# A perceiver block on one core: spare products for TensorE at the start and in the last three iterations

## The diff under test

TensorE gets products whose result nothing reads. At the beginning there are 25 (`EARLY`): POOL first fills a new tile `blank`, 128x256 in bf16, with zeros, and TensorE waits for that (`W_blank`) and multiplies `blank` with itself into `o_ps`. In iterations 16, 17 and 18 the table `SPARE` says how many stand directly ahead of a step, ahead of its waits too: each loads the identity in bf16 as weights and takes 256 columns of w1 through it, again into `o_ps`. That is 37 in iteration 16, 63 in iteration 17 and 67 in iteration 18. Nothing is removed, and the other engines' orders stay, apart from POOL's new memset.

```diff
+EARLY = 25
+SPARE = {
+    (16, "B_xT", 0): 20, (16, "B_qkv", 0): 5, (16, "D_PV", 0): 4, (16, "D_yT", 0): 2, (16, "C_hT", 0): 6,
+    (17, "C_xT", 0): 32, (17, "D_PV", 0): 28, (17, "D_yT", 0): 2, (17, "D_pj", 0): 1,
+    (18, "C_xT", 0): 32, (18, "C_z", 0): 3, (18, "C_hT", 0): 28, (18, "C_y", 0): 4,
+}
...
+        blank = sb("blank", [P, D], BF16)
...
+            g.memset(blank[:, :], 0.0).then_inc(W_blank, 1)
             g.memset(halfneg[:, :], -0.5).then_inc(W_set, 1)
...
+            pe.wait_ge(W_blank, 1)
+            for n in range(EARLY):
+                mm(o_ps[:, 0:D], blank[:, 0:P], blank[:, :], start=True, stop=True)
             pe.wait_ge(L_tab, 16)
             h_tr(0, xb("P_h"))
...
                 for i, step in order:
                     k = step[0]
                     i1 = i - 1
+                    if isinstance(i, int):
+                        for n in range(SPARE.get((i, k, 0) if len(step) == 1 else (i, k, step[1]), 0)):
+                            mm(o_ps[:, 0:D], identb[:, :], w13T[0][:, 0, 0:D], start=True, stop=True)
```

More of the change, by code:

```diff
@@ L455, in perceiver @@
         W_set = sig("W_set")
-        W_tr, W_warm = sig("W_tr"), sig("W_warm")
+        W_tr, W_warm, W_blank = sig("W_tr"), sig("W_warm"), sig("W_blank")
         W_hi = sig("W_hi")
```

## The program it belongs to

```
x = x + xattn(layernorm(x), ctx, mask, ...)   # 16 heads over 257 context rows, gated
x = x + attn(layernorm(x), w_qkv, w_proj)     # causal self-attention in 32 rows, 4 kv heads, ternary weights
x = x + ffn(layernorm(x), w1, w2, w3)         # silu(q(x) w1) * (q(x) w3), quantised again, times w2
```

## Where the time went without the edit

| | |
|---|---|
| median of three runs | 593.45 us (590.78 to 594.42) |
| the profiled execution | 593.49 us, of it span 591.3 us |
| PE busy | 525.6 us, 89% |
| DVE busy | 448.9 us, 76% |
| ACT busy | 424.2 us, 72% |
| POOL busy | 323.9 us, 55% |
| mean granted clock of TensorE | 0.958 |

### Profiler output for the unedited kernel

The page is one execution under the profiler, slowest core; times in us unless marked ns, Lnnn a source line. Parts: engine busy times, 40 slices in busy tenths (PEclk is TensorE's granted clock), DMA queues, the critical chain, the costliest instruction groups (busy, mean ns, idle before and its releaser), DMA issues. The chain is left out here.

```text
span 591.3 us, 22164 instructions
## 1 busy us (share of the span) xinstructions
PE 525.6 (89%) x6950; PEld 437.1 (74%) x6950; DVE 448.9 (76%) x1389; ACT 424.2 (72%) x1208; POOL 323.9 (55%) x489
## 2 busy tenths in 40 slices
PE   5898989999999999999999999999999999975633
PEld 4686878787887878887887878887877878853422
DVE  2566585978878787878878787878788687789564
ACT  4987888787868777787868777786878777853221
POOL 4242848475655648475655657485655647364410
PEclk9999999999999999999999999999999999996565
DMA  7542503214132232314132332314132303000000
GB/s 249 172 111 76 157 2 112 75 34 97 43 99 54 77 74 63 84 31 115 27 90 54 84 69 70 75 36 118 25 85 53 101 16 99 20 25 7 21 9 9
DMA packets 42748, 41.60 MB, mean 70 GB/s; under 512 B 16080, under 2 KB 33488, under 8 KB 42704
## 3 DMA queue, kind: packets, MB, share of 16 engines
q1 hardware_dynamic: 42704, 41.03, 25.9%
HBM read 38.26 MB, written 2.75 MB: 69 GB/s over the span
## 5 line engine op out<-in xcount | busy, mean ns | idle before, releaser
L883 ACT ACTIVATE pr<-sm,nb 128x257 f32<-128x257 f32 x256 | 129.0, 508 | 8.4 <-DVE nb L1122 7.5
L667 POOL TENSOR_TENSOR cTl<-cx,cTh 128x516 fp32r<-128x516 f32 x64 | 85.9, 1342 | 75.9 <-ACT cTh L779 75.9
L1122 DVE CUSTOM_DVE_ANT_0 sm<-x_ps,mbias 128x257 f32<-128x257 f32 x256 | 99.9, 421 | 27.4 <-PE x_ps L1423 24.0
L1433 PE MATMUL x_ps<-tab,pr 128*128 128x128 f32 x512 | 71.6, 274 | 0.7 <-DVE o L1153 0.4
L779 ACT ACTIVATE pt<-x_ps 128x512 f32<-128x512 f32 x112 | 64.9, 594 | 10.2 <-PE x_ps L1433 6.9
L779 ACT ACTIVATE kk<-x_ps 128x257 f32<-128x257 f32 x128 | 49.2, 387 | 29.5 <-PE x_ps L1320 29.5
L1320 PE MATMUL x_ps<-cTh,wkTh 128*128 128x258 f32 x256 | 60.2, 317 | 0.4 <-ACT pt L779 0.3
L1433 PEld LDWEIGHTS x_ps<-tab,pr 128*128 128x128 f32 x512 | 57.2, 141 | 4.4 <-issue 2.0
L676 POOL TENSOR_TENSOR sr<-sv,halfneg 128x20 f32<-128x20 f32 x16 | 56.7, 3543 | 1.3
L1320 PE MATMUL x_ps<-wvTh,cTh 128*128 128x256 f32 x256 | 56.8, 303 | 0.2
L1423 PE MATMUL x_ps<-kk,qbd 32*64 32x257 f32 x1024 | 44.3, 400 | 10.6 <-POOL qbd L688 5.8
(11 more groups left out here) (188 smaller groups left out, 1340.7 us busy)
## 6 DMA issues: line engine op xcount, KB each, us to landing
cx<-in_ctx SPq DMA_DIRECT2D x64, 258.0 KB, 3.7
mbias<-mask_bias SPq DMA_DIRECT2D x64, 128.5 KB, 3.3
xq<-in_x SPq DMA_DIRECT2D x16, 128.0 KB, 2.1
xr<-in_x SPq DMA_DIRECT2D x16, 128.0 KB, 2.5
vx<-end_values SPq DMA_DIRECT2D x64, 32.0 KB, 2.0
vr<-self_values SPq DMA_DIRECT2D x64, 32.0 KB, 1.8
out<-yo SPq DMA_DIRECT2D x16, 128.0 KB, 2.2
fraw<-in_L_ffn_w SPq DMA_DIRECT2D x2, 704.0 KB, 4.7
```

What stands on the lines that cost most here:

```text
L667: g.tensor_tensor(cxbuf(cT[1], b)[:, :, :], cx[:, b % BT, :, :], cxbuf(cT[0], b)[:, :, :].bitcast(F32), ALU.subtract).then_inc(A_ctl, 1)
L883: sc.activation(pr[:, b % 2, gr, :], sm[:, b % 2, gr, :], ACT.Exp, bias=nb[:, n:n + 1], scale=-1.0, accum_out=st[:, 0, b, gr:gr + 1]).then ...
L1122: v.tensor_tensor_reduce(out=sm[:, b % 2, gr, :], in0=xb(f"S{b}", gr)[:, 0:LK], in1=mbias[:, b, :], scale=1.0, scalar=0.1 * NEG, op0=ALU.a ...
L1433: last = tr(xb(f"PT{b}{c}")[:, gr * P:(gr + 1) * P], pr[:, b % 2, gr, c * P:(c + 1) * P], ident)
```

## Measured

Faster: a run takes 0.63% less time than it did.

| | before | after |
|---|---|---|
| median of ten runs each, taken together | 591.88 us (590.78 to 594.42) | 588.66 us (587.11 to 589.85) |
| ratio, 95% interval | | 0.9937 (0.9923 to 0.9951) |
| the profiled execution | 593.49 us, span 591.3 | 588.98 us, span 586.8 |
| PE busy | 525.6 us | 542.5 us |
| DVE / ACT / POOL busy | 448.9 / 424.2 / 323.9 us | 447.2 / 424.1 / 325.0 us |

The change takes 3.2 us, 0.63% of the time: less than the 1% that a measurement of this kernel tells from no change by single runs, and certain by ten. The predicted 588.1 us is 0.6 off, within 586.0 to 591.0. The saving behind that time was forecast as 5.4 us and is 3.2. Of these 2.2 us, 1.6 are the basis: the profiled execution of before, 593.49, lies that much above the median of ten runs of the same kernel.

What follows compares the result with a forecast made beforehand. It took TensorE at half clock on the last three iterations' chain, and at the start, as the bound. From 593.49 us, 1.2 (start) + 5.5 (tail) - 1.3 (clock falls) = 5.4 saved gave 588.1 us, range 586.0 to 591.0.

Steps and rivals of the forecast that it cites:

- The bound: Last three iterations: one chain of engines taking turns, where a PE step counts in full and runs at half speed.
- the price of a spare product: Any spare product on TensorE: 0.108 us at full clock, 0.217 at half.
- C_y at 569.65: Iteration 17, second half: C_y could start about 569.65 instead of 570.64 us, -1.0.
- The page's rule: Tail: slow clock priced as throttled time times a half, worth 25 us, giving 568 us; rival 5, chance 0.01.
- The start, -1.2: First transposes and K products: 25 early products give full clock from about 6.6 us; -1.2 us, bounds 0 and -1.3.
- Rival 2: Start: nothing won, as zeros may not raise the clock or it falls awaiting converted weights; 589.3 us, chance 0.14.
- Iteration 16, -0.95: From C_hT on PE is on the path: C_hT 0.82 to 0.51, C_y 1.48 to 0.83; -0.95 us.
- B_xT, B_qkv and D_PV gain nothing: Iteration 16 ahead of C_hT: no gain, since DVE does softmax and quantising beside these steps.
- Iterations 17 and 18: Full clock on PE's chain steps: -1.5 and -1.65 us in the halves of iteration 17, -1.4 in iteration 18.
- the 1.3 set aside: Uncertain pauses ahead of D_PV (17) and the last C_hT: clock falls as likely as not, costing 1.65 and 0.95, half taken.
- Rival 3: Tail: spare products at half clock overrun their pauses and delay real ones; +6.1, 599.6 us, chance 0.05.
- The sum: Whole kernel: 1.2 at the start plus 5.5 in the tail less 1.3 saves 5.4 us, giving 588.1 us.

Runs made afterwards that it cites:

- hold_fill: The change plus 20 products in pauses up to the first scores, and larger groups in the tail's pauses; 585.50 us, 0.9865 of the kernel before.
- tail_long: The change without its short groups of 1 to 6 in the tail, the 25 and the five large groups kept; 589.06 us, 0.9945 of the kernel before.
- tail_double: The change with its five long tail groups doubled to 40, 64, 56, 64 and 56; 592.23 us, 0.9995 of the kernel before.
- after_again: The changed kernel itself run once more, nothing altered; 587.44 us, 0.9920 of the kernel before.
- start_only: The change with only the 25 early products and no groups in iterations 16 to 18; 592.82 us, 1.0009 of the kernel before.
- tail_half: The change with its five long tail groups halved to 10, 16, 14, 16 and 14; 589.43 us, 0.9932 of the kernel before.
- start_hold: The 25 early products plus 6, 6 and 8 ahead of the first query products and two score steps, no tail groups; 591.26 us, 0.9985 of the kernel before.
- before_again: The kernel before, unchanged, in one further profiled run; 590.76 us.
- tail_only: The change without the 25 early products and their wait, tail groups kept; 589.52 us, 0.9943 of the kernel before.
- hold_fill_again: The kernel hold_fill run once more beside the changed kernel on one chip; 585.50 us, 0.9885 of the kernel before.

## Afterwards

### Why the prediction held, and which of its steps did not

**The bound.** Right. Slow PE steps on the chain of the last three iterations cost in full: with the clock full everywhere, hold_fill gains 0.94 + 1.66 + 1.62 + 0.52 + 0.95 = 5.69 us in the stages for which the prediction had summed 5.5, each within 0.16 of its term. So is the price of a spare product: 32 take 3.66 us and 64 take 7.15, 0.112 to 0.114 each, with 0.108 predicted. Two readings on the way were off without harm. The 11.5 us of the earlier trace rows are the three waits ahead of C_xT alone (1.27, 5.12, 5.11); those ahead of D_PV and C_hT come on top. And C_y at 569.65 is not what its terms give (568.23 + 0.3 + 0.81 = 569.34): D_pj stands ahead of C_y, and its terms, 0.43 + 0.25 + 0.29, give 569.67. In hold_fill C_y begins 3.26 us behind D_PV instead of 4.23, 0.97 sooner.

**The page's rule.** By the rows the 50 us of slow time are worth 5.7, measured now. The Trainium skill, page "TensorE: Matmul & The Clock Gate", part "HAM oscillation — how this bites in real kernels", makes 25 us of them; the trace doesn't agree with it where PE waits for other engines.

**The start, -1.2.** This term failed: after's start gave nothing. Rival 2 is what came, by neither of the ways that it named: zeros do raise the clock (at 5.84, under products of zeros alone), and it holds in the wait for the converted weights. It falls at the first scores, at 19.49, behind pauses of 0.88 and 1.25 us with 0.69 us of scores between. "What they are meant to give is full clock from about 6.6 on" was the step that failed: its rows end at 12.63, and it asked for no pause behind them. What brings the fall stays open: the same two pauses passed without one in tail_long and tail_double, and pauses of 0.88 and 1.08 in after_again.

The size was wrong too. after reaches the first scores 0.91 us sooner than the profile of before, but its table landed 0.52 sooner; from the transposes to the scores it wins 0.39, where the prediction has 1.2. What it left out is POOL: at full clock PE waits 0.63 us for the context's low part `cTl` (10.24), a wait that the slow PE of before did not have. The 25 products are not free either: where the clock rises late, they end behind `hn`. In start_only, hold_fill and tail_half the transposes begin 0.5 us behind the end of `hn` instead of 0.15, so they are 0.35 late, where the prediction has 0.2 at worst. That start_hold's time of -1.35 us comes near the term is in part luck. The earlier trace rows showed one start of several: without any early products the clock rises at 12.18, 10.29 or 16.48.

**Iteration 16, -0.95.** Right to 0.01 in C_hT and C_y. "B_xT, B_qkv and D_PV gain nothing" failed: 0.45 us come there (the 0.73 of the table less the shift of 0.28). With B_qkv at full clock, POOL's `rc` begins sooner (543.60, 0.57 ahead of DVE's `hb`), and `hb` takes 0.67 instead of 1.12 us, having stood beside `rc` for less of it. The thirteen traces fall into two groups: where the clock was slow over B_qkv (both of before, start_only, start_hold, tail_half), `rc` begins 0.12 or 0.13 ahead of `hb` and the stage takes 8.03 or 8.04; in the other eight it begins 0.57 or 0.58 ahead, and `hb` takes 0.66 to 0.68. The rows ahead of the prediction held no shared spell of DVE and POOL, and its last sentence took these as unchanged. `hb` ends 0.38 or 0.39 us behind `rc` in all thirteen (546.09 and 545.70 in before, 544.84 and 544.46 in after). The Trainium skill, page "SBUF — State Buffer", part "SBUF: two separate sides", has a DVE and a POOL instruction of certain kinds hold one pair of ports in turn, for a whole instruction; the ends of `hb`, and that of `x1`, agree. No run here moved `rc` alone, so that it is the cause is read from the traces and not shown apart.

**Iterations 17 and 18.** The clock fell three times where the prediction gave two falls even odds, and not in the pauses that it named as uncertain. The pause ahead of D_PV, reckoned as 2.7 us empty, was 1.62, since D_S had run slowly, and the fall came before it: at 555.38, behind C_xT's pause of 1.63 and the short steps that follow, where I had written that 1.6 may pass. The next one, at 565.62, lies behind D_PV, and the last behind the 2.42 ahead of C_hT, which kept its speed (0.51), while C_y lost its own (1.46). They cost 1.66 - 0.82, 1.62 - 0.66 and 0.95 - 0.32, in all 2.4 us, against the 1.3 set aside. The step that failed is to have judged each pause by its length, with 2.05 us from one fall as the measure. before_again alone refutes it: there the clock fell at 535.95, 1.35 us behind the end of the last C_z pair. Nor does the pattern of pauses decide alone: with the same groups after_again and tail_only kept the clock through D_S of 17 (9.35 and 9.36 us from C_xT to D_PV), and fell behind D_PV and ahead of the last C_y. That little work between two pauses helps a fall fits these rows and is not shown apart.

**Rival 3.** Its mechanism is real: at 64 products C_xT is 1.7 us late, and the saving is gone. In the change it shows once, in the 0.28 us by which B_xT is late, and costs nothing there.

**The sum.** The time came out right, 588.1 against 588.66 and 587.44, and the saving of 5.4 us too large. From trace to trace the start gave 0 of 1.2 and the falls took 1.1 more than allowed; against that stand 0.45 not foreseen and 1.55 of the stall of `x1`, which the profile of before held by accident. So that the time came within 0.6 us is luck in good part. The 0.76 that after lost before iteration 16 is the start's 0.91, less 1.03 for the second fall and 0.87 for a load that comes late, and 0.2 of drift the other way: ACT waits 1.07 us for a context tile at 490.39 in after, 0.22 in before. Slips of 0.4 to 0.9 at that place stand in eight of the thirteen traces, after and hold_fill_again among them, and not in the other five, hold_fill and both of before among them. What decides them was not tried and stays open.

### What to carry to other kernels

Price a slow clock by the stage and not by the time it lasts: only PE steps for which the chain waits count, and here they were 5.7 of 50 us. Spare products pay there: with the long groups halved most of the saving stayed, and filling the pauses nearly to their ends kept the clock up throughout. What runs past the end of a pause is paid where the chain waits for the next step. Ahead of trusting a difference of a few microseconds, take a second trace of the kernel before: two executions of it differed here by 1.07 us at the start and 1.56 in one stage, and a prediction read from one of them took over both accidents.

### What the hardware showed that I had not expected

- Products of all-zero operands raise the clock as others do: it rose at 5.84 in after, with nothing but `blank` on TensorE since 1.10.
- A pause need not be long for the clock to fall: it fell behind 0.88 and 1.25 us (19.49), and behind 1.63 us and short steps (555.38) in after. The same pauses passed in other traces (0.89 and 1.25 in tail_long, 1.62 in after_again); the 5.11 us ahead of C_xT passed without a fall when 42 products filled them.
- The same kernel's clock rises at different times from one execution to the next: 12.18 and 10.29 in before, 16.48 in tail_only, whose TensorE starts as that of before; in the ten traces with the 25 products it was between 4.13 and 7.01. The Trainium skill, page "TensorE: Matmul & The Clock Gate", Part 1, says that this varies from run to run, by about 500 ns either way; the traces agree that it varies, but by more than that (1.9 us between the two of before). Between before_again and tail_only it moved the first scores by about 2.2 us.
- A DVE instruction of 0.42 us took 1.97 beside a POOL instruction of 1.95, and ended 0.29 us after it.
